# Odd experts scatter into a second, cleared array; one accumulating transfer adds it to the output

## What was changed

There is a second array `odd_d` in memory, as large as `out`. POOL clears it after the attentions: `bv_sb`, a bias that is no longer needed by then, is set to zero and copied out 16 times. The scatters of the even experts go into `out` as before, those of the odd experts into `odd_d`, and each waits only for the one before into the same array. When both chains have landed, a transfer adds `odd_d` to `out`, and POOL waits for that.

```diff
+    odd_d = nc.dram_tensor("odd_d", (T, D), F32, kind="Internal").ap()
...
-        scattered = sem("scattered")
+        scattered = [sem(f"scattered{e}") for e in range(2)]
+        odd_cleared = sem("odd_cleared")
+        odd_zero = sem("odd_zero")
+        odd_added = sem("odd_added")
...
             pool.memset(ones[:, :], 1.0).then_inc(const_ready, 1)
+            pool.memset(bv_sb[:, :], 0.0).then_inc(odd_zero, 1)
+            pool.wait_ge(odd_zero, 1)
+            pool.dma_start(odd_d.rearrange("(b p) d -> p b d", p=P),
+                           bv_sb[:, :].unsqueeze(1).broadcast_to((P, TB, D))).then_inc(odd_cleared, 16)
 
             pool.memset(chunk_steps[:, 0:NCH - 1], float(CHUNK)).then_inc(const_ready, 1)
...
+            pool.wait_ge(odd_cleared, 16)
             for i in range(E // 2):
                 for e in range(2):
                     pool.wait_ge(y_ready, 2 * i + e + 1)
-                    if 2 * i + e:
-
-                        pool.wait_ge(scattered, 16 * (2 * i + e))
+                    if i:
+
+                        pool.wait_ge(scattered[e], 16 * i)
                     rows = slice(CAP * e, CAP * (e + 1))
                     pool.indirect_dma_start(
-                        out, bass.IndirectOffsetOnAxis(idx_scatter[:, 2 * i + e:2 * i + e + 1], 0), y_e[i][rows, :], None,
-                        compute_op=ALU.add).then_inc(scattered, 16)
-            pool.wait_ge(scattered, 16 * E)
+                        odd_d if e else out, bass.IndirectOffsetOnAxis(idx_scatter[:, 2 * i + e:2 * i + e + 1], 0),
+                        y_e[i][rows, :], None, compute_op=ALU.add).then_inc(scattered[e], 16)
+            for e in range(2):
+                pool.wait_ge(scattered[e], 16 * (E // 2))
+            pool.dma_start(out, odd_d, max_dma_last_dim=4096, accum_op=ALU.add).then_inc(odd_added, 16)
+            pool.wait_ge(odd_added, 16)
```

## The computation

```python
gate_logits = jnp.einsum('bnd,ed->ben', x, gate_query)
affinity = _sinkhorn(gate_logits / jnp.exp(log_temp))          # 6 rounds over tokens and experts
gates, idx = jax.lax.top_k(affinity, CAP)                      # CAP = 64 tokens for each of E = 16 experts
expert_in = jnp.take_along_axis(x[:, None, :, :], idx[..., None], axis=2)
h = jax.nn.gelu(jnp.einsum('becd,edf->becf', expert_in, w1) + b1[None, :, None, :])
expert_out = jnp.einsum('becf,efd->becd', h, w2) + b2[None, :, None, :]
out = out.at[jnp.arange(b)[:, None, None], idx].add(gates[..., None] * expert_out)
...
x = x + _L0_ffn_ref(_layernorm(x, axis=-1), ...)
```

## Where the time went without the edit

| | us |
|---|---|
| three timed runs, median | 1238.32 |
| the profiled execution, whole | 1242.35 |
| its span | 1240.6 |
| its time outside the span (1242.35 less 1240.6) | 1.75 |
| first scatter issued | 1152.63 |
| last pair's results begin (L1365) | 1212.38 |
| last scatter issued | 1234.40 |

### Profiler output for the unedited kernel

One profiled execution on the slowest core, in us unless ns is written; L12 is line 12 of the kernel. 1 busy time (PEld: TensorE's weight loads), 2 busy tenths in 40 slices (PEclk: granted clock), 3 DMA queues, 4 the chain that ended last, 5 costly groups with the idle time before them and its releaser, 6 DMA issues.

```text
span 1240.6 us, 29815 instructions
## 1 busy us (share of the span) xinstructions
PE 1065.1 (86%) x12342; PEld 493.1 (40%) x12342; DVE 875.9 (71%) x2026; ACT 705.8 (57%) x784; POOL 162.6 (13%) x261
## 2 busy tenths in 40 slices
PE   4677999999999999999999999999999996113980
PEld 2342342322323334444644555555544524111550
DVE  4878467377778887988878888888889804682330
ACT  0005647877677876768767787678857791100010
POOL 3005243111120011000000000100010000004123
PEclk9886899999999999999999999999999996556995
DMA  4141278411020000132213111110020001935961
GB/s 164 30 125 51 80 111 119 140 38 49 14 73 7 15 15 15 49 97 58 95 48 101 28 29 41 53 29 29 15 67 16 15 2 34 355 73 144 322 216 15
DMA packets 85143, 92.31 MB, mean 74 GB/s; under 512 B 20512, under 2 KB 77536, under 8 KB 85008
## 3 DMA queue, kind: packets, MB, share of 16 engines
q1 hardware_dynamic: 78504, 81.35, 23.2%
q10 hardware_dynamic: 4584, 6.88, 1.8%
q0 software_dynamic: 1920, 2.16, 1.1%
HBM read 74.73 MB, written 15.63 MB: 73 GB/s over the span
## 4 chain that ended last, share of the span: by engine, by line
PE 77%; DVE 12%; issue 4%; ACT 3%; DMA 3%; POOL 1%; SPq 0%; DVEq 0%; ACTq 0%; POOLq 0%
PE po L1439 23%; PE g L1527 16%; PE scores L1415 14%; PE scores L1419 6%; PE g L1512 3%; PE g L1592 2%; ACT probs L985 2%; PE g L1485 2%; PE g L1616 2%; PE g L1476 2%; PE g L1502 1%; PE g L1518 1%; DMA out<-wxq_sb,idx_scatter 1%; POOL probs L934 1%; PE g L1506 1%
## 5 line engine op out<-in xcount | busy, mean ns | idle before, releaser
L985 ACT ACTIVATE probs<-scores 128x1024 f32<-128x1024 f32 (+2 forms) x736 | 676.8, 967 | 299.8 <-PE scores L1419 162.8
L1218 DVE TENSOR_REDUCE mx<-g 128x1 f32<-128x400 f32 (+1 forms) x1024 | 527.3, 568 | 73.4 <-PE g L1527 63.1
L1527 PE MATMUL g<-cross_region,even_region 96*32 96x400 bf16 (+1 forms) x4096 | 308.2, 336 | 0.2
L1415 PE MATMUL scores<-even_region,cross_region 99*32 99x512 bf16 (+1 forms) x3264 | 253.2, 380 | 4.4 <-ACT probs L985 4.4
L1439 PE MATMUL po<-probs,cross_region 128*32 128x512 f32 (+1 forms) x1664 | 224.0, 594 | 0.8 <-ACT probs L985 0.8
L1527 PEld LDWEIGHTS g<-cross_region,even_region 96*32 96x32 bf16 x4096 | 121.3, 95 | 176.9 <-DVE mx L1218 76.7
L1439 PE MATMUL po<-probs,self_region 128*32 128x512 f32 (+3 forms) x1280 | 156.1, 563 | 8.7 <-POOL probs L934 8.3
L1415 PEld LDWEIGHTS scores<-even_region,cross_region 99*32 99x32 bf16 (+1 forms) x3264 | 98.5, 97 | 102.1 <-issue 47.2
L1419 PE MATMUL scores<-self_region 36*128 36x512 bf16 (+3 forms) x640 | 107.7, 364 | 7.3 <-ACT probs L985 6.8
L902 POOL TENSOR_TENSOR rstd<-mv,half 128x1 f32<-128x1 f32 x48 | 27.2, 566 | 590.5 <-DVE mv L1059 590.2
L934 POOL TENSOR_SCALAR_AFFINE_SELECT probs<-probs 128x256 f32<-128x256 f32 x128 | 62.1, 492 | 265.2 <-ACT probs L985 264.4
(11 more groups left out here) (202 smaller groups left out, 851.6 us busy)
## 6 DMA issues: line engine op xcount, KB each, us to landing
cross_region<-in_w SPq DMA_DIRECT2D x16, 1024.0 KB, 12.4
even_region<-xq_d SPq DMA_DIRECT2D x192, 64.0 KB, 2.3
self_region<-in_w ACTq DMA_DIRECT2D x6, 1024.0 KB, 6.8
self_region<-in_w SPq DMA_DIRECT2D x6, 1024.0 KB, 12.6
cross_region<-xk_d SPq DMA_DIRECT2D x24, 200.1 KB, 10.1
xb<-in_x SPq DMA_DIRECT2D x32, 128.0 KB, 2.9
xb<-x_d SPq DMA_DIRECT2D x32, 128.0 KB, 2.6
probs<-in_w SPq DMA_DIRECT2D x4, 1024.0 KB, 12.8
```

The costliest lines, as they stand in the source:

```text
L985: act.activation(probs[0:rows, s % 4, :, off:], ps[s % 2][0:rows, :, off:], ACT.Exp, scale=LSCALE if QUADS[n][0] == "self" else 1.0).then_ ...
L1218: dve.reduce_max(mx[:, k % 2, b, h, c:c + 1], g[:, 0:n_keys], AX_X).then_inc(g_free, 1)
L1415: mm = pe.matmul(ps[s % 2][c:c + n_keys, a, :], k_cross[0:NS * DH + 3, h, i * P + c:i * P + c + n_keys], rhs, start=True, stop=True)
L1527: mm = pe.matmul(g[q:q + 32, 0:n_keys], q_max[k % 2][0:NS * DH, h, b * P + q:b * P + q + 32], k_cross[0:NS * DH, 4 * (k % 4) + h, start:st ...
```

## A guess before measuring

Scatters waiting for one another were taken to bound the kernel's end. Two chains free 18.9 us, the adding transfer (14.15 us, after a wake-up) takes most back, the clear is free: 1238.32 - 4.75 = 1233.6 us, range 1227 to 1246.

## Timing with the edit

Run time went down by 0.53%.

The changed kernel takes 1231.61 us in the median of 7 runs (1229.24 to 1234.61); the kernel before, beside it, 1238.87 us (1234.87 to 1241.63). The ratio is 0.9947 with a 95% interval of 0.9928 to 0.9967, so 4.1 to 8.9 us less. Forecast were 4.75 us less, and 1233.6 us. The profiled execution took 1230.3 us with a span of 1228.5.

The account below looks back on a forecast made before the run.

Parts of the forecast that it names:

- What bounds the end of the kernel: From 1206.95 us on only scatters, 3.9 us a piece, each waiting for the last; the final one lands at 1237.5.
- The two chains: Scatters at the end: backlog gone, last odd one begins at 1214.7 and lands at 1217.85; frees 18.9 us.
- The adding transfer: Adding `odd_d` to `out` after the last scatter, from 1218.6 us: 2.10 MB in 14.15 us.
- The factor of two passes: In the adding transfer, `out` is fetched as well as `odd_d`: two passes at 354 GB/s, 11.85 us of data.
- the rest: The adding transfer's time besides data, 2.3 us: 1.40 of issue, 0.40 with nothing moving, about 0.5 to the landing.
- Its issue: POOL issuing the adding transfer's 512 rows: nothing beyond 1.40 us if rows move meanwhile; otherwise 2.4 or 9.8 us more.
- The prices a row: Bounds on the adding transfer's issue on POOL: 512/128 x 0.95 us by the gather, 512/64 x 1.40 by the scatter.
- The clear: On POOL ahead of the router's table, at about 1050 us: 15.2 us of issue for 2048 rows, hidden, cost nothing.
- the rival in which it delays the router: The clear holds POOL for 44.8 us, making the router 14 us late: 1247.6 us; chance 0.06.
- The sum: End of work at 1218.6 + 14.15 = 1232.75 us against 1237.5: 4.75 us less, 1233.6 us.
- the forecast's own range: The forecast case: the adding transfer takes 10.5 to 16.4 us, so the kernel 1229.9 to 1235.8 us; chance 0.40.

Follow-up runs that it names:

- the one-at-a-time kernel: The changed kernel with both arrays, clear and adding transfer, but each scatter waits for the one before, whichever array; 1252.34 us, ratio to before 1.0116.
- the merged scatters: The kernel before with one scatter for each pair of experts into the output alone, no second array, clear or adding transfer; 1216.17 us, ratio 0.9832.
- the two other profiles with one chain: The kernel before, unedited, profiled again (profiled execution 1240.72 us), and the kernel before with the clear of the second array alone (ratio 1.0010).

## Looking back

### Why the prediction came out right, step by step

- **What bounds the end of the kernel**: the chain of scatters, held by turnaround and not by the engines that move the data. Shown by the one-at-a-time kernel, and again by the merged scatters.
- **The two chains**: from the last results to the even scatter 0.62 us (forecast 0.62), to the odd one 1.72 (1.70), its landing 3.05 (3.15), the wake-up 0.57 (0.71).
- **The adding transfer**: 13.5 us against 14.15. The factor of two passes was right, and the runs gave two sizes: the data took 10.4 us, not 11.85, since a copy in 4 KB rows runs at 406 to 414 GB/s and not at the 354 of the weight loads that I had halved; the rest took 3.1 us, not 2.3.
- **Its issue**: I took it that first rows move while POOL issues later ones. They don't: POOL is done at 1212.9, and nothing moves before 1213.5. It cost little, because the issue grows far less than the rows: 1.02, 1.15 and 1.95 us for 256, 512 and 2048. The prices a row by which I bounded it, 3.8 and 11.2 us, have no counterpart.
- **The clear**: free, as forecast, but by a wider margin: 1.40 us of issue where I took 15.2. So the rival in which it delays the router had nothing behind it.
- **The sum**: 4.75 us less was forecast, 6.6 and 4.6 were measured. Both ends were off a little, the same way. From the last results to the last landing the forecast's own numbers make the new end 20.4 us (1212.38 to 1232.75), and it is 19.5, most of that by the adding transfer. For the old end I had 25.1 us, from the one profile; the two other profiles with one chain have 26.1 and 26.6. The traces thus give 5.6 to 7.1. Why the first profile was shorter is only argued: its first pair came 2.7 us late, so that its scatters met less of the weight loads.
- **Where luck helped**: the adding transfer came within 0.65 us because the data was 1.45 us too dear in the forecast and the rest 0.8 too cheap. The chances allowed for that: the forecast's own range had only 0.40.

### What to carry to other kernels

A chain of small transfers that wait for each other is priced by links, not by bytes: count the links, see what each takes beside the other traffic, and compare that with the supply. Two links at once help only if they need not be brought together again at a price. Here that was a transfer of 2 MB for the sake of 0.5 MB of rows, and it gave back two thirds of the gain; making half as many links, with the steps that resolve conflicts put ahead on engines that had time, kept nearly all of it (20 of 20.9 us).

### What the runs showed of the hardware

- POOL's time for a direct transfer grows far less than its rows: 1.02 us for 256, 1.15 for 512, 1.95 for 2048 with an addition, 1.40 for the clear's 2048; an indirect addition takes 1.40 us for 64 rows and 1.55 for 128.
- An adding transfer within memory, in rows of 4 KB, runs at 205 to 219 GB/s with the engines full, a copy at 406 to 414.
- Two scatters under way at once into different arrays land in 7.4 and 7.5 us beside the weight loads; one by itself took 6.7 to 8.2 (medians by buffer, in the profiles where scatters follow one another).
- An indirect addition of 128 rows lands in 3.7 to 8.9 us, one of 64 rows in 3.1 to 8.2 (medians by buffer).
